# Mixture of experts: routed tiles of 128 tokens and accumulating stores in place of all experts on all tokens

## What was changed

Each token is computed only by the two experts that it uses. During the scan stage the 39 tiles of a DRAM buffer `slots` are filled with empty rows, which point to spare rows of the accumulator. The gate stage becomes a routing stage: it computes the gate, counts for every token its position in the list of its expert, and scatters the normalized row of each token, with weight and token number, twice to `slots` by 32 indirect DMAs. Each expert's list is padded to whole tiles of 128 rows, 39 tiles at most. Meanwhile all experts' weights are loaded and split into SBUF, and `res` with the gated bias goes to the DRAM buffer `acc`. The expert stage loads a tile, transposes it, makes the hidden layer with tokens on the partitions (matmuls of 512 and 256 columns), transposes it back, applies bias and ReLU, splits, makes the output, weights it, and adds its rows to `acc` by an indirect DMA. The expert of a tile is read from `eid` into a register. At the end `acc` is copied to the output. The gate's own products are now made in one float32 pass. The diff, cut to its core:

```diff
                 sp.dma_start(raw[:, n % 2, :, :, :], io["s_wbc"][n + 2, :, :]).then_inc(w_in[n % 2], 16)
+                if n < TILES:
+                    sp.wait_ge(q["empty"], 2)
+                    sp.dma_start(t["slots"][n * P:(n + 1) * P, :], empty[:, :]).then_inc(q["filled"], 16)
+            sp.wait_ge(q["filled"], 16 * TILES)
...
+            pool.memset(empty[:, :], 0.0).then_inc(q["empty"], 1)
+            pool.iota(empty[:, 1:2].bitcast(I32), [[0, 1]], base=B * S, channel_multiplier=1).then_inc(q["empty"], 1)
...
-def gate_phase(nc, io, t):
+NB = B * QB
+TILES = NB * 2 + EXPERTS - 1
+XROW = D + 2 + D - P
+W0, W2, W1 = 0, HID, HID + HC * D
+WFULL, WLOW = W1 + HID, W1
+
+def route_phase(nc, io, t):
...
+            for e in range(E):
+                sp.dma_start(wlo[:, e, :].bitcast(F32), io["e_w"][e, :, 0:WLOW]).then_inc(w_in[e], 16)
+                sp.dma_start(whi[:, e, W1:].bitcast(F32), io["e_w"][e, :, W1:]).then_inc(w_in[e], 16)
+            sp.wait_ge(q["const"], 1)
+            sp.dma_start(t["acc"][B * S:, :], zero[:, :]).then_inc(q["acc"], 16)
+            sp.wait_ge(q["res"], NB)
+            sp.dma_start(t["acc"][0:B * S, :].rearrange("(b p) d -> p b d", p=P), t["res"][:, :, :]).then_inc(q["acc"], 16)
+            sp.wait_ge(q["acc"], 32)
...
+            pool.wait_ge(q["dup"], G)
+            pool.wait_ge(q["k"], POS_STEP)
+            for b in range(NB):
+                pool.indirect_dma_start(t["slots"], bass.IndirectOffsetOnAxis(ap=pos[0][:, b:b + 1], axis=0),
+                                        xrow[:, b, :], None).then_inc(sc_a[b // 8], 16)
+            for b in range(NB):
+                if b % 8 == 0:
+                    pool.wait_ge(q["w1row"], b // 8 + 1)
+                pool.indirect_dma_start(t["slots"], bass.IndirectOffsetOnAxis(ap=pos[1][:, b:b + 1], axis=0),
+                                        xrow[:, b, :], None).then_inc(q["sc_b"], 16)
+            pool.wait_ge(q["sc_b"], 16 * NB)
...
+            def weights(e):
+                act.wait_ge(w_in[e], 32)
+                act.activation(whi[:, e, 0:WLOW], wlo[:, e, :].bitcast(F32), ACT.Copy).then_inc(q["whi"], 1)
+                s1 = whi[0:P // 2, e, W1:]
+                act.activation(s1, s1.bitcast(F32), ACT.Copy).then_inc(q["whi"], 1)
...
+            step(dve.tensor_tensor(ebc[:, :, :].rearrange("p e b -> p b e"), one0[:, :, :], one1[:, :, :], ALU.add))
+            assert n == ONEHOT_STEP, n
...
+            dve.wait_ge(q["r_mm"], 1)
+            flat = "p e b -> p (e b)"
+            step(dve.tensor_tensor_scan(incl[:, :, :].rearrange(flat), notfirst[:, :, :].rearrange(flat), psr[:, 1, :, :].rearrange(flat), 0.0, ALU.mult, ALU.add))
...
+            for k, one in enumerate((one0, one1)):
+                step(dve.tensor_tensor(c1[:, :, :], one[:, :, :], place[:, :, :].rearrange("p e b -> p b e"), ALU.mult))
+                step(dve.tensor_reduce(posf[k][:, :, :], c1[:, :, :], AX, ALU.add))
+                step(dve.tensor_copy(pos[k][:, :], posf[k][:, :, :].rearrange("p b a -> p (b a)")))
+            assert n == POS_STEP, n
+            step(dve.tensor_tensor(tcmp[:, :, :], jtile[:, :].unsqueeze(2).to_broadcast([P, TILES, E]), tinc[:, :].unsqueeze(1).to_broadcast([P, TILES, E]), ALU.is_ge))
...
+            def low(e):
+                dve.wait_ge(q["whi"], 2 * e + 2)
+                dve.tensor_copy(tmp[P // 2:, :], whi[P // 2:, e, W1:].bitcast(F32)).then_inc(q["wlo"], 1)
+                dve.tensor_tensor(wlo[:, e, :], wlo[:, e, :].bitcast(F32), whi[:, e, 0:WLOW], ALU.subtract).then_inc(q["wlo"], 1)
+                dve.wait_ge(q["wlo"], 3 * e + 1)
+                dve.tensor_tensor(whi[P // 2:, e, W1:], whi[P // 2:, e, W1:].bitcast(F32), tmp[P // 2:, :], ALU.subtract).then_inc(q["wlo"], 1)
+            def second(h):
+                dve.wait_ge(sc_a[h], 16 * 8)
+                s = slice(8 * h, 8 * h + 8)
+                dve.tensor_copy(xrow[:, s, 0:1], w1[:, s, :]).then_inc(q["w1row"], 1)
+            low(0)
+            low(1)
+            second(0)
+            low(2)
+            second(1)
+            low(3)
             for i in range(NB):
                 dve.wait_ge(q["b_mm"], i + 1)
...
+            for e in range(4, E):
+                low(e)
...
+            def logits(g):
+                pe.wait_ge(q["t_ev"], 2 * g + 2)
+                for b in range(4):
+                    tk = slice(b * P, (b + 1) * P)
+                    pe.matmul(psg[:, 4 * g + b, :], xT[g % 2][:, 0, tk], gw[:, 0, :], start=True, stop=False)
+                    last = pe.matmul(psg[:, 4 * g + b, :], xT[g % 2][0:P // 2, 1, tk], gw[0:P // 2, 1, :], start=False, stop=True)
+                last.then_inc(q["g_mm"], 1)
...
+            pe.wait_ge(q["k"], ONEHOT_STEP)
+            flat = "p e b -> p (e b)"
+            pe.matmul(psr[:, 0, :, :].rearrange(flat), tri[:, :], ebc[:, :, :].rearrange(flat), start=True, stop=True)
+            pe.matmul(psr[:, 1, :, :].rearrange(flat), ones[:, :], ebc[:, :, :].rearrange(flat), start=True, stop=True).then_inc(q["r_mm"], 1)
...
+        RX = 6
+        whi, wlo, b1 = t["whi"], t["wlo"], t["b1"]
...
+            for i in range(TILES):
+                if i >= RX:
+                    sp.wait_ge(q["add"], 16 * (i - RX + 1))
+                sp.dma_start(xt[:, i % RX, :], t["slots"][i * P:(i + 1) * P, :]).then_inc(xt_in[i % RX], 16)
+            sp.wait_ge(q["add"], 16 * TILES)
+            sp.dma_start(out.rearrange("b s d -> (b s) d"), t["acc"][0:B * S, :]).then_inc(q["stored"], 16)
...
+        def _(pool):
+            for i in range(TILES):
+                pool.wait_ge(q["y"], i + 1)
+                if i:
+                    pool.wait_ge(q["add"], 16 * i)
+                pool.indirect_dma_start(t["acc"], bass.IndirectOffsetOnAxis(ap=xt[:, i % RX, 1:2].bitcast(I32), axis=0),
+                                        yb[:, i % 2, :], None, compute_op=ALU.add).then_inc(q["add"], 16)
...
+            def features(i):
+                act.wait_ge(q["xt_mm"], i + 1)
+                act.activation(xh[:, i % 2, :], psx[:, 0:2 * P], ACT.Copy).then_inc(q["xh"], 1)
+            def evict(i):
+                act.wait_ge(q["h_mm"], i + 1)
+                act.activation(hs[:, i % 2, :], psh[:, 0:HID], ACT.Copy).then_inc(q["h_ev"], 1)
+            def relu(i, e):
+                if i >= 2:
+                    act.wait_ge(q["hl"], i - 1)
+                for c in range(HC):
+                    if c in (0, 4):
+                        act.wait_ge(q["ht"], 2 * i + (2 if c else 1))
+                    k = slice(c * P, (c + 1) * P)
+                    act.activation(hr[:, i % 2, k], psT[:, k], ACT.Relu,
+                                   bias=b1[:, bass.ds(e, 1), c:c + 1].rearrange("p a c -> p (a c)")).then_inc(q["relu"], 1)
+            features(0)
+            features(1)
+            evict(0)
+            for i in range(TILES):
+                e = act.value_load(t["eid"][0:1, i:i + 1], min_val=0, max_val=EXPERTS - 1)
+                relu(i, e)
+                if i + 1 < TILES:
+                    evict(i + 1)
+                if i + 2 < TILES:
+                    features(i + 2)
...
+            def features(i):
+                dve.wait_ge(q["xh"], i + 1)
+                if i >= 2:
+                    dve.wait_ge(q["h_mm"], i - 1)
+                dve.tensor_tensor(xl[:, i % 2, :], psx[:, 0:2 * P], xh[:, i % 2, :], ALU.subtract).then_inc(q["xl"], 1)
+            def split(i):
+                dve.wait_ge(q["relu"], HC * i + HC)
+                if i >= 2:
+                    dve.wait_ge(q["y_mm"], i - 1)
+                dve.tensor_copy(hh[:, i % 2, :], hr[:, i % 2, :]).then_inc(q["hh"], 1)
+                dve.wait_ge(q["hh"], i + 1)
+                dve.tensor_tensor(hl[:, i % 2, :], hr[:, i % 2, :], hh[:, i % 2, :], ALU.subtract).then_inc(q["hl"], 1)
+            def weigh(i):
+                dve.wait_ge(q["y_mm"], i + 1)
+                if i >= 2:
+                    dve.wait_ge(q["add"], 16 * (i - 1))
+                dve.tensor_scalar(yb[:, i % 2, :], psy[:, i % 2, 0:D], xt[:, i % RX, 0:1], None, ALU.mult).then_inc(q["y"], 1)
+            features(0)
+            features(1)
+            for i in range(TILES):
+                split(i)
+                if i + 2 < TILES:
+                    features(i + 2)
+                if i:
+                    weigh(i - 1)
+            weigh(TILES - 1)
...
+            def features(i):
+                pe.wait_ge(xt_in[i % RX], 16 * (i // RX) + 16)
+                if i:
+                    pe.wait_ge(q["xl"], i)
+                pe.transpose(psx[:, 0:P], xt[:, i % RX, 2:2 + P], t["ident"][:, :])
+                pe.transpose(psx[:, P:2 * P], xt[:, i % RX, 2 + P:], t["ident"][:, :]).then_inc(q["xt_mm"], 1)
+            def w(x, e, a, b):
+                return x[:, bass.ds(e, 1), a:b].rearrange("p a n -> p (a n)")
+            def hidden(i, e):
+                pe.wait_ge(q["xl"], i + 1)
+                if i:
```

(224 more changed lines are left out.)

185 lines of the change are left out of this document (60 added, 125 removed).

## The program it belongs to

```
def _L0_ffn_ref(x, gate_w, gate_b, w1, b1, w2, b2):
    N_EXPERTS = 8
    TOP_K = 2
    ...
    logits = xr @ gate_w.T + gate_b
    probs = jax.nn.softmax(logits, axis=-1)
    topv, topi = jax.lax.top_k(probs, TOP_K)
    topv = topv / jnp.sum(topv, axis=-1, keepdims=True)
    tok_w = jnp.zeros((N, E), dtype=xr.dtype).at[jnp.arange(N)[:, None], topi].add(topv)
    out = jnp.zeros((N, C), dtype=xr.dtype)
    for e in range(E):
        h = jax.nn.relu(xr @ w1[e].T + b1[e])
        y = h @ w2[e].T + b2[e]
        out = out + tok_w[:, e:e + 1] * y
    return out.reshape(B, T, C)
h = h + _L0_ffn_ref(_layernorm(h, axis=-1), ...)
```

## Where the time went without the edit

| | before |
|---|---|
| median of 3 runs | 2831.64 us (2830.35 to 2832.97) |
| the profiled execution | 2835.82 us |
| its span in the trace | 2834.0 us |
| TensorE matmul busy | 2251.2 us (79%) |
| VectorE busy | 1989.5 us (70%) |
| ScalarE busy | 1271.9 us (45%) |
| GpSimd busy | 955.5 us (34%) |
| mean share of the DMA queues | 14.4% in the largest |

### One profiled run, no edit

How to read it: one execution, slowest core, us unless ns; L and a number is a source line. 1 busy time by engine, 2 the same in 40 slices (tenths; PEclk the granted TensorE clock), 3 DMA queues, 4 the chain that set the end, 5 groups by cost and what they waited for, 6 DMA issues and landing times. The chain is left out here.

```text
span 2834.0 us, 43272 instructions
## 1 busy us (share of the span) xinstructions
PE 2251.2 (79%) x15948; PEld 1921.4 (68%) x15948; DVE 1989.5 (70%) x3467; ACT 1271.9 (45%) x2093; POOL 955.5 (34%) x819
## 2 busy tenths in 40 slices
PE   2688878887888788888744449999997569999998
PEld 2466667766667677677634337777776558898897
DVE  4468767776777677767646769999997536656555
ACT  1466666666666666667622322223222123323222
POOL 4144454445444544444420014445544001000000
PEclk7789999999999999999957669999998569999999
DMA  3322212221311132212000000110000010100000
GB/s 105 61 42 78 42 42 79 52 46 40 84 42 42 41 78 46 49 39 53 18 26 0 0 11 26 28 28 26 26 28 14 1 40 21 39 19 19 19 19 22
DMA packets 81202, 105.76 MB, mean 37 GB/s; under 512 B 11839, under 2 KB 71659, under 8 KB 79126
## 3 DMA queue, kind: packets, MB, share of 16 engines
q1 hardware_dynamic: 80182, 101.96, 14.4%
q0 software_dynamic: 864, 1.77, 0.2%
HBM read 51.82 MB, written 3.17 MB: 19 GB/s over the span
## 5 line engine op out<-in xcount | busy, mean ns | idle before, releaser
L1498 POOL TENSOR_TENSOR sc_y_all<-sc_y_all,sc_hc 128x1024 f32<-128x1024 f32 x96 | 228.4, 2403 | 256.4 <-DVE sc_h L1520 256.4
L640 ACT ACTIVATE big<-ps,ext_cols 128x512 f32<-128x512 f32 x360 | 241.8, 684 | 92.8 <-PE ps L988 92.7
L1867 ACT ACTIVATE ex_hr<-ex_psh,ex_b1e 128x512 f32<-128x512 f32 x192 | 129.9, 691 | 334.8 <-PE ex_psh L1134 293.5
L767 DVE TENSOR_REDUCE mmax<-ps 128x2 f32<-128x512 f32 (+1 forms) x360 | 232.7, 683 | 43.9 <-PE ps L945 39.1
L1480 ACT ACTIVATE sc_dA<-sc_dt_all,sc_a 128x1020 f32<-128x1020 f32 x96 | 110.2, 1149 | 330.6 <-DVE sc_h L1520 330.6
L1930 PE MATMUL ex_psy<-ex_whi,ex_hh 128*128 128x192 f32 x768 | 213.6, 278 | 12.9 <-DVE res L1891 12.9
L1520 DVE TENSOR_TENSOR_SCAN sc_h<-sc_dA,sc_dB 128x1024 f32<-128x1024 f32 x96 | 214.0, 2268 | 0.0
L1932 PE MATMUL ex_psy<-ex_whi,ex_hl 128*128 128x192 f32 x768 | 213.4, 278 | 0.0
L1931 PE MATMUL ex_psy<-ex_wlo,ex_hh 128*128 128x192 f32 x768 | 213.2, 278 | 0.0
L534 POOL TENSOR_TENSOR gl<-big,gh 128x768 fp32r<-128x768 f32 x80 | 148.6, 1857 | 185.2 <-ACT gh L697 182.1
L1876 POOL TENSOR_TENSOR ex_wlo<-ex_raw,ex_whi 128x2688 fp32r<-128x2688 f32 x8 | 47.8, 5973 | 482.6 <-ACT ex_whi L1861 482.6
(11 more groups left out here) (331 smaller groups left out, 7495.4 us busy)
## 6 DMA issues: line engine op xcount, KB each, us to landing
stk<-prt SPq DMA_DIRECT2D x480, 96.0 KB
sc_raw<-in_s_wbc SPq DMA_DIRECT2D x49, 256.0 KB, 2.7
ex_raw<-in_e_w SPq DMA_DIRECT2D x9, 1344.0 KB, 5.6
wraw<-in_weights SPq DMA_DIRECT2D x5, 2112.0 KB, 8.2
wth<-wt_dram SPq DMA_DIRECT2D x40, 192.0 KB, 3.2
rows<-rows_dram SPq DMA_DIRECT2D x5, 384.0 KB
wt_dram<-wt SPq DMA_DIRECT2D x1, 1536.0 KB
out_dram<-res SPq DMA_DIRECT2D x1, 1536.0 KB, 5.7
```

The source lines that it names most:

```text
L640: act.activation(dst, src, ACT.Exp, bias=t["ext"][:, col:col + 1]).then_inc(s["pt"][x], 1)
L767: dve.tensor_reduce(mmax[x][:, q, h0:h0 + m], bank[:, :].rearrange("p (h n) -> p h n", h=m), AX, ALU.max).then_inc(s["v1_rd"][x], 1)
L1498: pool.tensor_tensor(y, y, hc[:, n % 2, hf, :], ALU.add).then_inc(q["y"], 1)
```

## Forecast, written ahead of the run

TensorE was taken to bound the kernel where the change acts. Routing ends at 2335, plus 10 filling, 269 for tiles and 12 for last store and copy: 2626, rounded to 2630 us, range 2560 to 2730.

## On the chip

Change in run time: -9.5%.

| | before | after |
|---|---|---|
| median of 4 executions | 2830.99 us (2829.43 to 2832.97) | 2561.68 us (2557.37 to 2563.18) |
| span of the profiled execution | 2834.0 us | 2555.6 us |
| first instruction of the gate or routing stage | 2253.4 us | 2239.0 us |
| first tile or last bias addition, where the expert stage begins | 2313.2 us | 2348.5 us |
| from there to the end | 521 us | 207 us |

The ratio is 0.9046, 95% interval 0.903 to 0.9062: 269 us less. The expert stage lost 314 us, the stage before it grew by 50 us (60 to 109.5 us). The tower and the scan stage, which the diff leaves alone but for the 39 fills, ended 14 us earlier in this execution; in five other executions of the new upstream code the routing stage began at 2242.7 to 2247.3 us, so several of those 14 us are the spread of single executions.

A forecast was written before the change was run, and what follows sets the result against it.

The forecast's parts named there:

- the tiles: Expert stage's tile loop: 39 tiles at 6.9 us each with handovers and register loads, 269 us.
- the routing stage: Former gate stage, from 2253.4: positions, 32 scatters, then 4 us to land; ends at 2335, 22 us later than before.
- the filling: Start of the expert stage: filling the expert pipeline costs 10 us.
- last store and copy to the output: End of the expert stage: the last store and the copy to the output take 12 us.
- The products: TensorE per tile: five 512-column and five 256-column matmuls 1.77 us, 18 of 192 columns 2.0 us.
- The eight transposes: TensorE per tile: eight transposes, at most 0.175 us each as at the low clock, 1.4 us.
- handovers and register loads: Tile loop: allowance that takes a tile from 5.2 us of TensorE work to 6.9 us.
- The stores as a second chain: Tile loop: accumulating stores run one after the other, 1.05 us issue and 2.7 to 5.7 us landing, 4 to 7 us each.
- The way in which the kernel could have become slower: Tile loop: each accumulating store takes 12.5 us instead of 6, 488 us, 2845 us in all; chance of slower 0.04.
- The clock: Tile loop, main upside risk of time: gap-ridden TensorE at the lower level needs near 9 us a tile, 2710 us in all.
- the weights load and split beside this: Routing stage: loading and splitting the weights runs beside positions and scatters, with no time of its own in the sum.
- Positions: Routing stage: token positions known about 38 us after its start; then 32 scatters take 40 us.

## Looking back

### Why the prediction was right, and which of its terms were mis-sized

**The main cause** is the number of tiles. Before, every expert ran on all 2048 tokens, 8 x 16 = 128 blocks of 128 tokens, and TensorE paced the stage: 482 us on the chain, 3.77 us a block. Now at most 39 tiles are run, and TensorE paces that loop too, busy in 159.00 of 159.00 us of its steady part at 4.64 us a tile: 39 x 4.64 = 181 us. A routed tile costs 0.87 us more than a block before, which is the eight transposes at 0.11 us, but 89 of 128 are gone. With eight more, empty, tiles the loop took 35.8 us more, 4.5 us each, so the time goes with their number. The expert stage fell from 521 to 207 us, the stage before it grew from 60 to 109.5 us, and the medians differ by 269 us.

**The forecast** was 2630 us with a range of 2560 to 2730; measured 2561.68. Direction and cause were right. The time lies 1.7 us inside the range's lower end, and that it lies inside is partly luck: the tiles took 88 us less than forecast, the routing stage 27 us and the filling 10 us more. With the routing stage as forecast the time would have been near 2534 us, below the range. The stage also began 14 us earlier in this execution.

| term | forecast | measured in the trace |
|---|---|---|
| start of the gate or routing stage | 2253.4 | 2239.0 |
| routing stage | 82 us | 109.5 us |
| filling the expert pipeline | 10 us | 19.9 us |
| the tiles | 269 us | 173.1 us |
| last store and copy to the output | 12 us | 14.1 us |
| sum | 2626 | 2555.6 |

The forecast's 269 us count 39 tiles; the 173.1 us are the 38 distances between them, as the first tile falls into the filling. Tile for tile it is 269 against 181 us.

**The tile was taken as 6.9 us and is 4.64: the mis-sized term.** The products were right: 1.77 us for the hidden layer, forecast 1.77; 1.99 us for the output (18 at 0.11 us), forecast 2.0. The eight transposes were priced at 0.175 us each, "at most" and "as at the low clock", 1.4 us. That reading was not right: in the stretch of the kernel before from which it comes the granted clock went from 0.50 to 1.00, so 0.175 us is a mean over both levels. In the new kernel transposes follow each other at 0.21 us in the routing stage, at a clock of 0.50, and at 0.11 us in the tile loop, at 1.00, where the eight take 0.88 us. The 1.7 us added for handovers and register loads do not exist: the loop makes the next tile's hidden layer and an earlier tile's output while ScalarE and VectorE work on this one, and TensorE has no gap. That term was an allowance without a row behind it. On single transposes the Trainium skill, "TensorE: Matmul & The Clock Gate", Part 4: PE-mode transpose, has about 275 ns for 128x128 in one kernel's context, beside a bf16 figure in isolation. This trace agrees, with a median of 272 to 273 ns for 128x128 of float32, but since they overlap the distance between them, 0.11 us, is what a tile pays.

**The stores as a second chain: the estimate held, at its lower end.** The accumulating stores, each waited for before the next, were forecast at 4 to 7 us each. The last two, which wait only for the store before, are 4.26 us apart (3.5 us from issue to landing), 0.38 us under the tile's 4.64. With one output pass left out, 0.66 us of TensorE's work, a tile took 4.22 us and not 3.98, and the loop gave back 12.8 us of the possible 25 (38 x 0.66); with overwriting stores as well it took 3.96. So with adding stores a further cut of TensorE's work pays only for its first 0.4 us a tile.

**The way in which the kernel could have become slower** was 12.5 us for an adding store, 2845 us in all. It did not happen. With each store made twice a tile took 8.04 us, 4.02 us a store, and the kernel 2706.03 us: even twice the stores would leave it faster than before. The Trainium skill, "DMA: Bandwidth & Descriptors", Anatomy of one DMA — SWDGE (gpsimd) path, fits a transfer issued by GpSimd with 2.0 us and its bytes at 436 GB/s; for the 128 x 768 = 98 KB of a tile that makes an estimate of 2.2 us. The overwriting store agrees, 2.3 us from issue to landing; the adding store took 3.5 us, and there the measurement decides.

**The clock** was the named risk: about 9 us a tile if TensorE had gaps and ran at the lower level. In the loop it has none, and its clock is granted at 1.00. It was 0.65 while the pipeline filled, where the first tile's ten matmuls took 3.58 us in place of 1.77, and this is part of why that term took 19.9 us and not 10; the rest of that miss was not taken apart.

**The routing stage was forecast 27 us too short, and the failed step is "the weights load and split beside this".** The forecast added up three parts: the positions of the tokens, the 32 scatters of their rows to `slots`, and 4 us to land. Positions took 41 us (forecast 38) and the scatters 46 us (40: six of the 32 took 1.1 to 2.6 us in place of 0.96). With landing that would be some 90 us. The other 19 us came from VectorE: the splits of the weights and the additions of the gated bias share it, in program order, with copies that wait for scatters: the third split waits for the first eight scatters to land, the fourth for the next eight (until 2306), the 16 additions come after it (until 2332), and the last four splits, 15 us, after those. With the same instructions in another order, the splits put between the additions, the stage took 99.0 us in place of 111.6 (both to the first transposition of a tile). Then the copy of `res` to `acc`, 5.7 us behind the last addition, ended last. The additions alone, 10.3 us before, take 21.8: the new code lets each product of TensorE wait for the addition just before it, where the old one let it wait for the one before that, and an addition comes every 1.45 us. The clock was granted at 0.50 there, and at 0.60 on the mean of the old additions, 2302 to 2314 us. How much of the slowdown is the wait and how much the clock was not separated.

### What to carry to other kernels

Where TensorE paces a stage, price a change by the matmuls and transposes per tile at the clock of a busy stretch, and add handovers only if the order of instructions leaves a gap. Beside it write down the second chain, here the serialized adding stores, since it says how much further a cut can go (0.4 us a tile here). Work that is "beside" a chain is only beside it if no instruction ahead of it on its engine waits for that chain: read the engine's program order before counting it as hidden.

### What the runs showed of the hardware that was not expected

- An indirect store of 128 rows of 768 bytes takes GpSimd 1.55 us with addition and 0.96 us without; from issue to landing the median is 3.5 and 2.3 us.
- With TensorE waiting for 29 of 100 us in gaps of a few us, in the run with doubled stores, the clock was granted at 0.86 on the mean; in the routing stage, with 47.5 us of work in 109 us, it was 0.50 throughout.
- Reading the expert's number into a register for each tile cost TensorE no visible time: it is busy for 159.00 of 159.00 us, and its matmuls and transposes add up to the whole 4.64 us of a tile.
